# Six looked-up tables instead of four in block 2 of a recommendation tower, with ScalarE's order of work rearranged

## The chip, the cores and the metric

The kernel runs on one core of one Trainium2 chip. The metric is the device time of one execution in microseconds (us); three runs of the kernel before gave 165.83, 166.12 and 166.72 us, median 166.12 us. The profile shown was taken in an execution of its own, of 166.62 us. PE is TensorE (PEld its weight loads), DVE is VectorE, ACT is ScalarE, POOL is GpSimd, SP is SyncE; ACTq and SPq are the DMA issues of ACT and SP.

## What is computed

For each of 512 samples, 32 table rows of 256 floats are looked up, all 496 dot products of pairs of rows are formed, 16 dense features are appended, and a three-layer MLP ends in one number. All is float32.

```
e = stack([tbl_0[ids[:, 0]], ..., tbl_31[ids[:, 31]]], axis=1)     # [512, 32, 256]
z = einsum('bnd,bmd->bnm', e, e)[:, iu, ju]                        # pairs i < j: 496 numbers
h = concatenate([z, dense_ctx], axis=1)                            # [512, 512]
h = maximum(h @ W_top1 + b_top1, 0)                                # 512
h = maximum(h @ W_top2 + b_top2, 0)                                # 256
y = h @ W_top3                                                     # [512, 1]
```

Some tables have 12,500 rows, the others 1,000 or 1,250. The smallest tables fit in SBUF as 8 chunks of 128 rows.

## The kernel before, in words

The samples go in four blocks of 128 (blocks 0 to 3). A **fetch** brings 128 table rows, one to a partition, and feeds a **group** of four samples with 32 fields each. GpSimd issues one indirect DMA (a gather, L382) for each fetch, in order, into a ring of 24 buffers; it waits only for the buffer's last reader. Three fetches (numbers 43, 83 and 109, `SINGLE`) are instead put together from 384 single-row DMAs, of which SyncE issues 320 and ScalarE 64, two behind each pair from pair 10 to 41 (`some_rows`).

`HOTS = (0, 4, 4, 2)` says how many fields of each block are not gathered but **looked up**. Such a table is loaded whole into `hot_sb`; VectorE makes a mask (ids equal to the row number, eight instructions, L634), and TensorE multiplies table by mask: one **unit** is one table for one block, 16 steps (8 chunks times 2 halves of the 256 columns, each step two matmul records, L451), summed in the PSUM bank `hot_ps`. ScalarE copies the bank to `hot_xt` (`copy_looked_up`, L788), and the next unit may start only when that copy is done (`hot_copied`), since there is one bank. With h fields of a block looked up, its 32 groups take 32 - h fetches: each fetch carries fewer fields for its own four samples and, in the columns left over, one field for the last 4h samples of the block. So the last h groups of a block come out of `last_xt`, all together behind its last pair (`gram_last`).

Fetches go in **pairs**: 118 fetches, 59 pairs, pairs 0 to 58. The order is written out by hand in tables indexed by pair. In its pass for pair p TensorE transposes the two fetches of pair p (L400), forms the dot products of pair p-1 (`gram_pair`, L415), then does the steps of a lookup (`LOOKUP_AT`), then pieces of the MLP of a finished block (`MLP_AT`: h1 at L481, h2 at L526, y at L538). VectorE in its pass does the MLP's ReLUs of the pass before, copies the transposed pair out of PSUM (`copy_pair`, L320 and L328), makes a mask where one is due (two passes ahead of the unit), and then copies dot products from PSUM to `z` (`DOTS_AT`, L301 and L308). ScalarE in its pass does ReLUs, then `load_at` (tables, ids, weights), then `move_dots` (four DMAs for each block that rearrange `z`, L753; the first of them waits until both engines have copied the block's dot products), then `copy_looked_up`, then `place` (puts looked-up values beside the transposed ones, L334), then its half of the dots, then two single rows. Behind block 3's groups the MLP of block 3 is done in four sets of 32 samples (`first_sets`, L497, and `add_set`, L507), two of them with their own passes (`SET_AT`, `SUM_AT`).

`DOTS_AT` is computed, not written: a part of the dot products is due two passes after the pass in which its last group's fetch comes in, in pieces of 2, 4 or 8 copies. In the kernel before, the end of block 2 comes out as four copies in pass 43, four in pass 44 and eight in pass 45.

Of the kernel before, what the change touches and what calls it, by code (L numbers as in the profile page):

```python
# [26 lines left out]
BLOCKS = BATCH // BLOCK  # L27
# [2 lines left out]

HOTS = (0, 4, 4, 2)
HOT = max(HOTS)
HOT_CHUNKS = 8
HOT_BATCH = BATCH - BLOCK
UNIT = tuple((l, b) for b in range(BLOCKS - 1) for l in range(HOT - HOTS[b + 1], HOT))
UNITS = len(UNIT)
UNIT_STEPS = HOT_CHUNKS * CHUNKS
MASKS = 3  # L40
# [42 lines left out]
FIRST_IDLE_PASSES = (26, 36)  # L83


SET_AT = {52: 0, 55: 1}
SUM_AT = {56: 0}


def block_of(fetch):  # L90
# [18 lines left out]
def dots_by_pair():  # L109

    at = {}
    for part, (_, end) in enumerate(PARTS[:-1]):
# [9 lines left out]
        for i, piece in enumerate(pieces):  # L122
# [3 lines left out]

DOTS_AT = dots_by_pair()

MOVE_AT = {**{21 + n: ((0, n),) for n in range(MOVES)}, **{35 + n: ((1, n),) for n in range(MOVES)},
           46: ((2, 0), (2, 1)), 47: ((2, 2), (2, 3))}  # L130


def mlp_stages():

    at = {}
    for n in range(2 * N1):
        at.setdefault(26 + n, []).append(("h1", 0, n // 2, n % 2, 2))
    for m in range(N2):
        at.setdefault(35 + m, []).append(("h2", 0, m))
    at.setdefault(38, []).append(("y", 0))  # L140
    for n in range(N1):
        at.setdefault(40 + n, []).append(("h1", 1, n // 2, n % 2, 2))
    for m in range(2, N1):
        at.setdefault(42 + m, []).append(("h1", 1, m, 0, 1))
    for m in range(N2):
        at.setdefault(47, []).append(("h2", 1, m))
    at.setdefault(48, []).append(("y", 1))
    for m in range(N1):
        at.setdefault(48 + m, []).append(("h1", 2, m, 0, 1))
    for m in range(N2):  # L150
        at.setdefault(53, []).append(("h2", 2, m))
    at.setdefault(54, []).append(("y", 2))
    return at


# [3 lines left out]
def lookups_by_pair():  # L159

    at = {}
    pair = 1
    for unit in range(UNITS):
        first = 0
        for steps in (5, 5, 6) if unit in (0, 1, 2, 7) else (3, 3, 3, 3, 4) if unit > 7 else (4, 4, 4, 4):
            at[pair] = (unit, first, first + steps)
            first += steps
            pair += 1
    return at
# [5 lines left out]
FIRST_USE = {l: min(n for n, (table, _) in enumerate(UNIT) if table == l) for l, _ in UNIT}  # L175
UNIT_START = {unit: pair for pair, (unit, first, _) in LOOKUP_AT.items() if first == 0}

LOAD_AT = {1: ("table", 1, 0), 2: ("table", 1, 1), 4: ("table", 2, 0), 5: ("table", 2, 1), 6: ("ids", 1),
           7: ("table", 3, 0), 8: ("table", 3, 1), 9: ("ids", 2),
           **{10 + n: ("w1_packed", n) for n in range(PACKED)}, 16: ("w2",),  # L180
           **{24 + n: ("w1", n) for n in range(SLOTS)}}

# [1 line left out]
def tower_kernel(nc, ids, single_ids, hot_ids, hot_tables, tables, dense, w1, w1_packed, w2, vectors, y):  # L184
    with ExitStack() as ctx:
# [530 lines left out]
        def _(act):  # L716
# [23 lines left out]
            def move_dots(b, n):  # L740
                if n == 0:
                    parts = sum(end <= BLOCK_GROUPS * (b + 1) for _, end in PARTS)
                    act.wait_ge(z_dve, parts)
                    act.wait_ge(z_act, parts)
                samples = slice(BLOCK * b, BLOCK * (b + 1))
                if n < len(ALONE):
                    quad, count, first = ALONE[n]
                    to = z_alone[first:first + count * FOURS, samples]
                else:
                    quad, count, first, to_quad = MOVED[n - len(ALONE)]  # L750
                    first += FIELDS * to_quad
                    to = z[first:first + count, FOURS:SLOTS, samples]
                act.dma_start(to, z[FIELDS * quad:FIELDS * quad + count, 0:FOURS, samples]).then_inc(moved[b], 16)  # L753

            def load_at(pair):
                if pair in LOAD_AT:
                    kind, *what = LOAD_AT[pair]
                    act.wait_ge(transposed, 2 * pair)
                    if kind == "table":
                        load_table(*what)  # L760
                    elif kind == "ids":
                        load_ids(*what)
                    elif kind == "w1_packed":
                        act.dma_start(w1_packed_sb[:, what[0], :], w1_packed[:, what[0], :]
                                      ).then_inc(w1_packed_loaded, 16)
                    elif kind == "w1":
                        act.dma_start(w1_sb[:, what[0], :], w1[:, what[0], :]).then_inc(w1_loaded, 16)
                    else:
                        act.dma_start(w2_sb[:], w2.rearrange("(k p) n -> p k n", p=P)).then_inc(w2_loaded, 16)
# [57 lines left out]

            for pair in range(PAIRS - 1):
                mlp_behind(pair)
                load_at(pair)  # L830
                for b, n in MOVE_AT.get(pair, ()):
                    move_dots(b, n)
                for unit in range(UNITS):
                    if UNIT_END[unit] == pair - 1:
                        copy_looked_up(unit)
                place(pair + 1)
                if pair == 2:
                    act.wait_ge(vec_loaded, 16)
                for part, piece in DOTS_AT.get(pair, ()):
                    dots(part, piece)  # L840
                if pair - 1 in SET_AT:
                    copy_set(SET_AT[pair - 1])
                some_rows(pair)

            part = len(PARTS) - 1
# [100 lines left out]
```

## Time and profile before

| what | value |
|---|---|
| device time, median of 3 runs | 166.12 us |
| device time of the profiled execution | 166.62 us |
| its span, first to last instruction | 164.8 us |
| mean granted TensorE clock | 0.990 |
| PE busy | 145.6 us (88% of the span) |
| PEld busy | 123.3 us (75%) |
| DVE busy | 93.5 us (57%) |
| ACT busy | 52.4 us (32%) |
| POOL busy | 110.1 us (67%) |
| mean DMA rate | 153 GB/s |

The shares are means over the whole span; several engines are busy at once. Pieces of TensorE overlap, so the time that a piece costs is the distance from its start to the next piece's start, not its own duration. In the page's list of the costliest groups a row gives line, engine, operation, what is written and read, the count, then busy time and mean duration of one, then the idle time in front of them with what ended it. POOL is counted busy only for the 0.95 us of each gather, and the 0.30 us between two gathers stand as idle.

### The profile page before, as it was taken

What the parts mean: (1) busy time and instruction counts of PE and PEld (TensorE: products, weight loads), DVE (VectorE), ACT (ScalarE), POOL (GpSimd) and SP (SyncE); (2) the same over time, 40 slices, a digit from 0 to 9 for tenths busy, and PEclk for the clock granted to TensorE, in tenths of its full rate; (3) what the DMA queues carried; (4) which work ended last, traced back from release to release, by engine and by line L of the source; (5) the groups of instructions that cost most, each with busy time, mean ns of one, the idle gap of its engine ahead of it and who ended that gap; (6) DMA issues with size and microseconds to landing.
All of it is one profiled execution on the core that took longest, in us unless ns stands there. A gap on an engine that the chain in (4) does not pass through costs nothing.

```text
span 164.8 us, 7532 instructions
## 1 busy us (share of the span) xinstructions
PE 145.6 (88%) x2978; PEld 123.3 (75%) x2978; DVE 93.5 (57%) x299; ACT 52.4 (32%) x163; POOL 110.1 (67%) x122
## 2 busy tenths in 40 slices
PE   6897999599798694989999999896978999998894
PEld 6895888488587583879998989675857896858473
DVE  2191355277638485395745954775791566649521
ACT  0000311033213242043613631444661343518620
POOL 3777777777777777777777777777777777760000
PEclk9999999999999999999999999999997799999999
DMA  1499699884957434476876434433344334330000
GB/s 38 128 331 338 220 285 287 290 228 153 294 164 232 118 106 125 120 219 191 238 230 178 125 116 113 117 117 104 107 120 129 103 110 119 99 101 30 4 0 0
DMA packets 11218, 25.25 MB, mean 153 GB/s; under 512 B 2926, under 2 KB 4430, under 8 KB 11184
## 3 DMA queue, kind: packets, MB, share of 16 engines
q0 software_dynamic: 5520, 15.08, 31.2%
q10 hardware_dynamic: 4876, 9.25, 17.2%
q1 hardware_dynamic: 788, 0.45, 1.0%
q8 instruction: 23, 0.38, 1.0%
q14 instruction: 11, 0.09, 0.2%
HBM read 24.55 MB, written 0.00 MB: 149 GB/s over the span
## 4 chain that ended last, share of the span: by engine, by line
SPq 52%; PE 23%; issue 13%; DMA 5%; POOL 3%; DVE 3%; ACT 0%
SPq L349 41%; SPq L344 10%; PE xt_ps L400 4%; PE gram_ps L415 4%; POOL rows L382 3%; DMA rows<-tables,idx 2%; PE hot_ps L497 2%; PE dve_ps L526 2%; PE act_ps L526 2%; PE dve_ps L481 2%; PE act_ps L481 2%; DVE z L308 1%; DMA ids_sb<-ids 1%; PE act_ps L507 1%; PE gram_ps L497 1%
## 5 line engine op out<-in xcount | busy, mean ns | idle before, releaser
L382 POOL DMA_INDIRECT rows<-tables,idx x115 | 109.4, 951 | 36.6 <-issue 27.2
L451 PE MATMUL hot_ps<-mask,hot_sb 128*128 128x128 f32 x320 | 45.7, 287 | 2.6 <-ACT hot_xt L788 2.2
L400 PE MATMUL xt_ps<-ident,rows 128*128 128x128 f32 x228 | 38.1, 280 | 10.5 <-DMA rows<-tables,idx 10.3
L451 PEld LDWEIGHTS hot_ps<-mask,hot_sb 128*128 128x128 f32 x320 | 38.6, 191 | 4.3 <-issue 2.8
L400 PEld LDWEIGHTS xt_ps<-ident,rows 128*128 128x128 f32 x228 | 26.7, 143 | 15.8 <-DMA rows<-tables,idx 13.2
L334 ACT COPY xt<-hot_xt 128x64 f32<-128x64 f32 (+1 forms) x43 | 10.2, 237 | 60.6 <-PE gram_ps L415 55.8
L415 PEld LDWEIGHTS gram_ps<-xt 128*32 128x32 f32 x1888 | 20.7, 112 | 10.6 <-issue 9.6
L328 DVE COPY last_xt<-xt_ps 128x64 f32<-128x64 f32 (+3 forms) x44 | 10.9, 249 | 29.8 <-PE xt_ps L400 29.2
L415 PE MATMUL gram_ps<-xt 128*32 128x32 f32 x1888 | 27.2, 199 | 0.6 <-DVE xt L320 0.6
L320 DVE COPY xt<-xt_ps 128x448 f32<-128x448 f32 (+2 forms) x43 | 26.6, 619 | 0.0
L317 DVE COPY xt<-xt_ps 128x512 f32<-128x512 f32 x16 | 11.0, 689 | 21.6 <-PE xt_ps L400 21.6
L301 ACT COPY z<-gram_ps 32x128 f32<-32x128 f32 (+1 forms) x56 | 19.4, 346 | 8.1 <-PE gram_ps L415 7.2
L301 DVE COPY z<-gram_ps 32x128 f32<-32x128 f32 (+1 forms) x56 | 19.2, 343 | 0.9
L634 DVE TENSOR_SCALAR mask<-hot_ids_sb,hot_number 128x128 f32<-128x128 int32 x80 | 16.7, 297 | 0.0
L459 PE MATMUL hot_ps<-ident 128*128 128x128 f32 x62 | 9.5, 326 | 1.6 <-POOL ident L372 1.6
L788 ACT COPY hot_xt<-hot_ps 128x256 f32<-128x256 f32 x10 | 6.2, 620 | 13.5 <-PE hot_ps L451 11.6
L459 PEld LDWEIGHTS hot_ps<-ident 128*128 128x128 f32 x62 | 9.2, 173 | 1.6 <-POOL ident L372 1.6
L308 DVE COPY z<-gram_ps 32x64 f32<-32x64 f32 (+1 forms) x32 | 8.4, 263 | 1.2 <-PE gram_ps L415 0.8
L308 ACT COPY z<-gram_ps 32x64 f32<-32x64 f32 (+1 forms) x32 | 8.5, 266 | 1.7 <-PE gram_ps L415 1.3
L788 ACT ACT_TABLE_LOAD x1 | 1.3, 1283 | 19.0 <-PE xt_ps L400 19.0
L481 PE MATMUL dve_ps<-z,w_packed_sb 128*128 128x128 f32 x48 | 7.3, 286 | 0.0
L481 PE MATMUL act_ps<-z,w_packed_sb 128*128 128x128 f32 x48 | 7.3, 286 | 0.0
(53 smaller groups left out, 88.6 us busy)
## 6 DMA issues: line engine op xcount, KB each, us to landing
single_rows<-tables SPq DMA_DIRECT2D x320, 1.0 KB
hot_sb<-hot_tables ACTq DMA_DIRECT2D x8, 512.0 KB, 5.5
w_sb<-w ACTq DMA_DIRECT2D x8, 256.0 KB
rows<-tables,idx POOLq DMA_INDIRECT x115, 4.4
w_packed_sb<-w_packed ACTq DMA_DIRECT2D x5, 256.0 KB
single_rows<-tables ACTq DMA_DIRECT2D x64, 1.0 KB
hot_ids_sb<-hot_ids ACTq DMA_DIRECT2D x3, 256.0 KB, 4.2
w_sb<-w ACTq DMA_DIRECT2D x1, 512.0 KB, 4.5
```

The lines of the kernel that those rows point to most:

```text
L301: last = copy(z_by_quad[FIELDS * jq:FIELDS * (jq + 1), q, first:end, :].rearrange("p g (h s) -> p g h s", s=FOURS), gram_ps[FIELDS * q:FIE ...
L308: last = copy(z_by_quad[FIELDS * jq:FIELDS * (jq + 1), q, first:end, lo:SLOTS], gram_ps[FIELDS * q:FIELDS * (q + 1), part % 3, 0:end - fir ...
L320: return copy(xt[:, bank, :, places].rearrange("p k l q f -> p (k l) q f")[:, :, :, 0:COLD[b]], xt_ps[:, bank, :, places, 0:OWN[b]].rearra ...
L344: _, starts = nc.values_load_multi_w_load_instructions(row_at[:, lo:hi], engines=[kind], min_val=0, max_val=(tables.shape[0] - 1) * ROW_BYTES,
L349: yield engine.dma_start(single_u8[p:p + 1, at, :], tables_u8[bass.ds(start, ROW_BYTES)]).then_inc(single_landed[at], 16)
L382: pool.indirect_dma_start(rows[:, n % RING, :], None, tables, bass.IndirectOffsetOnAxis(idx[:, fetch:fetch + 1], 0)).then_inc(rows_landed[ ...
L400: last = nc.tensor.transpose(xt_ps[:, fetch // 2 % 2, k, fetch % 2, :], x[:, P * k:P * (k + 1)], ident[:])
L415: last = nc.tensor.matmul(gram_ps[FIELDS * q:FIELDS * (q + 1), part % 3, at, :], x, x, start=(k == 0), stop=(k == CHUNKS - 1))
L451: last = nc.tensor.matmul(hot_ps[:, k, :], hot_sb[:, l, c, P * k:P * (k + 1)], mask[:, unit % MASKS, c, :], start=(c == 0), stop=(c == HOT ...
L459: nc.tensor.transpose(hot_ps[:, 0, :], ident[:], ident[:])
L481: last = nc.tensor.matmul(h1_ps[m], w1_packed_sb[:, s, P * m:P * (m + 1)], z[:, FOURS + s, samples] if s < FOURS else z_alone[:, samples], ...
L634: last = nc.vector.tensor_scalar(mask[:, unit % MASKS, c, :], hot_ids_sb[:, b, l, :], hot_number[:, c:c + 1], None, ALU.is_equal)
```

## The change

Block 2 now looks up six fields (`HOTS = (0, 4, 6, 2)`), so two more tables are loaded and there are twelve units; block 2 takes 26 fetches instead of 28, so there are 116 fetches in 58 pairs, 113 of them gathers. The order of the tables is reversed so that the two new ones come last. `SINGLE`, with fetches 43, 83 and 109, is unchanged. The units are packed closer: units 5 and 7 are done in two passes of eight steps, the others up to unit 9 in 5, 5 and 6 steps; units 8 and 9 end in passes 25 and 28; the last two units (10 and 11, for block 3) still end in passes 33 and 38. The MLP of block 0 starts three passes later (29 instead of 26), that of block 1 one pass earlier (39 instead of 40), that of block 2 one pass earlier (47 instead of 48), and so do the sets. The moves go one pass earlier. In ScalarE's pass, `copy_looked_up`, `place`, the dots and `copy_set` now come in front of `move_dots`, and `load_at` comes behind that.

By the unchanged rule of `DOTS_AT` the end of block 2 now comes out as four copies in pass 43, and twelve (four and eight) in pass 44.

```diff
-HOTS = (0, 4, 4, 2)
+HOTS = (0, 4, 6, 2)
-UNIT = tuple((l, b) for b in range(BLOCKS - 1) for l in range(HOT - HOTS[b + 1], HOT))
+UNIT = tuple((l, b) for b in range(BLOCKS - 1)
+             for l in reversed(range(HOT - HOTS[b + 1], HOT)))
...
-SET_AT = {52: 0, 55: 1}
-SUM_AT = {56: 0}
+SET_AT = {51: 0, 54: 1}
+SUM_AT = {55: 0}
...
-MOVE_AT = {**{21 + n: ((0, n),) for n in range(MOVES)}, **{35 + n: ((1, n),) for n in range(MOVES)},
-           46: ((2, 0), (2, 1)), 47: ((2, 2), (2, 3))}
+MOVE_AT = {**{20 + n: ((0, n),) for n in range(MOVES)}, **{34 + n: ((1, n),) for n in range(MOVES)},
+           44: ((2, 0), (2, 1)), 45: ((2, 2), (2, 3))}
...
-        at.setdefault(26 + n, []).append(("h1", 0, n // 2, n % 2, 2))
+        at.setdefault(29 + n, []).append(("h1", 0, n // 2, n % 2, 2))
     for m in range(N2):
-        at.setdefault(35 + m, []).append(("h2", 0, m))
-    at.setdefault(38, []).append(("y", 0))
+        at.setdefault(38 + m, []).append(("h2", 0, m))
     for n in range(N1):
-        at.setdefault(40 + n, []).append(("h1", 1, n // 2, n % 2, 2))
+        at.setdefault(39 + n, []).append(("h1", 1, n // 2, n % 2, 2))
+    at.setdefault(40, []).insert(0, ("y", 0))
     for m in range(2, N1):
-        at.setdefault(42 + m, []).append(("h1", 1, m, 0, 1))
+        at.setdefault(41 + m, []).append(("h1", 1, m, 0, 1))
     for m in range(N2):
-        at.setdefault(47, []).append(("h2", 1, m))
-    at.setdefault(48, []).append(("y", 1))
+        at.setdefault(46, []).append(("h2", 1, m))
+    at.setdefault(47, []).append(("y", 1))
     for m in range(N1):
-        at.setdefault(48 + m, []).append(("h1", 2, m, 0, 1))
+        at.setdefault(47 + m, []).append(("h1", 2, m, 0, 1))
     for m in range(N2):
-        at.setdefault(53, []).append(("h2", 2, m))
-    at.setdefault(54, []).append(("y", 2))
+        at.setdefault(52, []).append(("h2", 2, m))
+    at.setdefault(53, []).append(("y", 2))
...
-        for steps in (5, 5, 6) if unit in (0, 1, 2, 7) else (3, 3, 3, 3, 4) if unit > 7 else (4, 4, 4, 4):
+        for steps in (8, 8) if unit in (5, 7) else (5, 5, 6) if unit < 10 else (3, 3, 3, 3, 4):
...
-LOAD_AT = {1: ("table", 1, 0), 2: ("table", 1, 1), 4: ("table", 2, 0), 5: ("table", 2, 1), 6: ("ids", 1),
-           7: ("table", 3, 0), 8: ("table", 3, 1), 9: ("ids", 2),
+LOAD_AT = {1: ("table", 4, 0), 2: ("table", 4, 1), 4: ("table", 3, 0), 5: ("table", 3, 1), 6: ("ids", 1),
+           7: ("table", 2, 0), 8: ("table", 2, 1), 9: ("ids", 2),
+           15: ("table", 1, 0), 17: ("table", 1, 1), 18: ("table", 0, 0), 19: ("table", 0, 1),
...
             for pair in range(PAIRS - 1):
                 mlp_behind(pair)
-                load_at(pair)
-                for b, n in MOVE_AT.get(pair, ()):
-                    move_dots(b, n)
                 for unit in range(UNITS):
                     if UNIT_END[unit] == pair - 1:
                         copy_looked_up(unit)
...
                 if pair - 1 in SET_AT:
                     copy_set(SET_AT[pair - 1])
+                for b, n in MOVE_AT.get(pair, ()):
+                    move_dots(b, n)
+                load_at(pair)
                 some_rows(pair)
```

## Rows read from the trace of the kernel before

**Rows 1.** Timeline of POOL: start, duration, line, operation, then the idle time before.

```profile
4.99 0.94 POOL L382 DMA_INDIRECT rows<-tables,idx  x1 [0.30 <-issue]
...
146.58 0.95 POOL L382 DMA_INDIRECT rows<-tables,idx  x1 [0.30 <-issue]
```

**Rows 2.** Who waited for whom: us in total, times, the longest.

```profile
PE xt_ps L400 <- DMA rows<-tables,idx: 10.3, 9, 2.0
PE hot_ps L451 <- ACT hot_xt L788: 2.2, 1, 2.2
```

**Rows 3.** Timeline of TensorE, passes 9 to 12.

```profile
33.49 0.60 PE L400 MATMUL xt_ps<-ident,rows 128*128 128x128 f32 x4
...
35.85 0.60 PE L400 MATMUL xt_ps<-ident,rows 128*128 128x128 f32 x4
...
36.78 1.15 PE L451 MATMUL hot_ps<-mask,hot_sb 128*128 128x128 f32 x8
37.77 0.60 PE L400 MATMUL xt_ps<-ident,rows 128*128 128x128 f32 x4
```

**Rows 4.** Timeline of TensorE: a part of h2, a whole h1, the end of block 1.

```profile
84.30 0.46 PE L415 MATMUL gram_ps<-xt 128*32 128x32 f32 x32
...
85.66 0.94 PE L451 MATMUL hot_ps<-mask,hot_sb 128*128 128x128 f32 x6
...
97.34 1.06 PE L526 MATMUL act_ps<-h,w_sb 128*128 128x128 f32 x8
98.24 0.60 PE L400 MATMUL xt_ps<-ident,rows 128*128 128x128 f32 x4
...
117.66 1.16 PE L481 MATMUL act_ps<-z,w_packed_sb 128*128 128x128 f32 x8
...
118.88 0.60 PE L400 MATMUL xt_ps<-ident,rows 128*128 128x128 f32 x4
```

**Rows 5.** Timeline of TensorE, two starts of units.

```profile
66.03 1.13 PE L451 MATMUL hot_ps<-mask,hot_sb 128*128 128x128 f32 x8 [2.21 <-ACT hot_xt L788]
...
74.16 1.35 PE L451 MATMUL hot_ps<-mask,hot_sb 128*128 128x128 f32 x10 [0.43 <-issue]
```

**Rows 6.** Timeline of ScalarE around passes 21 and 22.

```profile
62.56 1.04 ACTq L753 DMA_DIRECT2D z_alone<-z  x1
...
64.42 0.82 ACTq L753 DMA_DIRECT2D z_alone<-z  x1
65.28 0.61 ACT L788 COPY hot_xt<-hot_ps 128x256 f32<-128x256 f32 x1 [1.34 <-issue]
```

**Rows 7.** Timeline of VectorE around pass 20, mask and dots.

```profile
60.07 1.65 DVE L634 TENSOR_SCALAR mask<-hot_ids_sb,hot_number 128x128 f32<-128x128 int32 x8
61.75 0.77 DVE L301 COPY z<-gram_ps 32x128 f32<-32x128 f32 x2
```

**Rows 8.** Gathers' times from issue to landing: whole trace, then window 120 to 150 us.

```profile
DMA to landing us min/median/max: 3.0/4.4/5.2
...
DMA to landing us min/median/max: 3.4/3.4/3.4
```

**Rows 9.** Timeline of TensorE, the start of pass 43 and the wait in pass 47.

```profile
112.31 0.38 PE L400 MATMUL xt_ps<-ident,rows 128*128 128x128 f32 x2
...
124.42 0.44 PE L400 MATMUL xt_ps<-ident,rows 128*128 128x128 f32 x2 [2.02 <-DMA rows<-tables,idx]
```

**Rows 10.** Timeline of VectorE in passes 45 and 46.

```profile
120.19 2.20 DVE L301 COPY z<-gram_ps 32x64 f32<-32x64 f32 x8
...
122.78 0.65 DVE L320 COPY xt<-xt_ps 128x480 f32<-128x480 f32 x1
```

**Rows 11.** Busy time by stretch: PE, PEld, DVE, ACT, POOL; then clock, DMA share, GB/s.

```profile
124.40:131.20 6.80, 6.78 (x101) 5.97 (x102) 3.15 (x10) 2.07 (x8) 5.26 (x6) 0.75 0.43 125
131.20:151.00 19.80, 19.34 (x449) 14.46 (x447) 12.41 (x40) 8.75 (x32) 12.36 (x14) 1.00 0.34 98
151.00:164.80 13.80, 10.54 (x169) 7.63 (x160) 5.28 (x20) 5.12 (x18) 0.00 (x0) 1.00 0.01 1
```

## Prediction, made before the changed kernel was run

> **What bounds the kernel now.** I read the timeline of POOL first. Gathers leave one behind the other from 4.99 to 146.58 us [rows 1]: 113 steps in 141.6 us, 1.253 us each, never held up for longer than the usual 0.30 us. So POOL is a metronome, and a kernel with two gathers fewer has its last rows 2.5 us earlier. Then the waits of TensorE [rows 2]: it waits for rows in nine places, 10.3 us in all, once for ScalarE's copy of looked-up values, 2.2 us. The last wait for rows ends at 124.42 [rows 9]; from there to 151.0, when it begins the last transposes, TensorE is busy for 26.1 of 26.6 us [rows 11]. The last gather leaves at 146.58 and takes some 3.4 us to land [rows 1, 8], that is 150.0, so at the end TensorE is at least 1 us late for it: the end is set by TensorE's work after the last wait, with the gathers close behind. What comes after 151.0 is a fixed tail of 13.8 us [rows 11]. The two bounds are within a few us of each other over the whole kernel, and the change trades one for the other: it takes 2.5 us from POOL and gives TensorE more work.
>
> So the question is at what time TensorE begins the pass from which nothing holds it up but its own work. Before, that is pass 49 at 131.2; after, with one pair fewer, pass 48 has the same work in front of it: 19.8 us to the last transposes, and the tail [rows 11]. The new span is the start of pass 48 plus 33.6 us.
>
> **The change, part by part.** All costs are distances from start to start. A pass without lookup or MLP costs 0.93 us: 35.85 to 37.77 is 1.92 us, less four lookup steps of 0.99 (36.78 to 37.77), so 0.245 a step, which six steps in 33.49 to 35.85 bear out (2.36 = 0.93 + 6 x 0.24) [rows 3]. A whole h1 costs 1.22 (117.66 to 118.88), a part of h2 0.90, the end of block 1 with its four groups out of `last_xt` 1.36 instead of 0.39, so 0.24 a group [rows 4]; y is four records where h2 has eight, an estimate of 0.5.
>
> Passes 9 to 42 before: 34 x 0.93 = 31.6; 118 lookup steps, 28.9; MLP of block 0 (four h1, two h2, y) 7.2; one and a half h1 of block 1, 1.8; the four groups 1.0. Sum 70.5 us in the 78.8 between 33.49 and 112.31 [rows 3, 9], so 8.3 us of waits, long ones and short. The change adds two units, 32 steps, 7.8 us, and half an h1 of block 1 more in this stretch, 0.4: 78.7 us. With no wait at all, pass 43 would begin at 33.5 + 78.7 = 112.2. So the two lookups fill just the holes that the gathers left.
>
> The waits that stay. (a) Looked-up copies. The next unit comes 0.93 us behind the end of the last, and the copy takes 0.61 [rows 6], so any 0.2 us by which ScalarE is late shows when TensorE is never idle otherwise. In front of the copy ScalarE has, from the pass before, the place, two dots copies, and a load or move that the change has put behind the dots. Before, a unit that ended in a pass with dots cost 0.43, and one behind moves 2.21 [rows 5]. That 2.21 came from the moves: issue of 1.04 from 62.56, again 0.82 from 64.42, and only then the copy at 65.28 [rows 6]. The new order puts the copy ahead of the moves of its own pass, but not ahead of those of the pass before. Unit 6 ends in pass 20, in which the first move of block 0 is now; it has to wait for VectorE's last dots of that block, which stand behind a mask of 1.65 from pass 19 and 2 x 0.77 of dots [rows 7]. I count VectorE from the transposes of pass 19: copy to 1.4, mask to 3.0, dots to 3.8, pair 20's copy to 4.6, dots to 5.4; ScalarE issues the move until 6.5, two single rows until 7.1, copies until 7.75, and unit 7 begins at 7.9 instead of at 5.4 (two passes of 2.36 and 2.14, and 0.93): 2.5 us. Nothing below 0 is possible here, and above it is bounded by rows of the same kind; I take 2.5. The six other changes of unit between 5 and 11 have eight or six steps in their last pass, which gives ScalarE 0.5 to 0.9 us more than the four steps in front of the 0.43; bounds 0 to 0.43 each, I take 0.2, 1.1 in all with rounding. (b) Gathers: once TensorE runs behind them they are landed; four more loads of 512 KB go out in passes 15 to 19. The landing times lie between 3.0 and 5.2 us, 3.4 in the quiet last part [rows 8], so a gather can come up to 1.8 us later while they run; the passes behind have no slack to win it back, bounds 0 to 1.8. I take 0, because TensorE in passes 16 to 18 is already up to 2 us behind them by the sum, and keep 0.5 on the high side of the rounding. Pass 43 then begins at 112.2 + 2.5 + 1.1 = 115.8, against 112.3 before.
>
> Pass 43 itself has six groups out of `last_xt`, 0.93 + 1.44 + 1.22: pass 44 begins at 119.4. Call that C. Pass 44 is 0.93 + 1.22, pass 45 is 0.93, so TensorE would form the dots of pair 45 at C + 3.6. They need VectorE's copy of pair 45, and VectorE now has twelve dots copies between its copies of pairs 44 and 45. Eight take 2.20 [rows 10], so twelve 3.3. VectorE: copy of 44 until C + 1.4, dots until 4.7, then the ReLU of h1 and the copy of 45, which took from 122.39 to 123.43 before [rows 10]: until 5.8, and 0.1 until TensorE goes on. Before, only eight copies stood there, one pass later, and TensorE was waiting for rows anyway, 2.02 us to 124.42 [rows 9]: that cover is gone, since at C + 3.6 = 123.0 its rows are in. A wait of 2.3 us, with ScalarE in the same place: its twelve end at C + 4.7 too, then come two moves of 1.8 (like 62.56 and 64.42 [rows 6]), the place, two more moves, until C + 8.3. Behind VectorE's copy: dots 0.39, two parts of h2 1.8, pass 47 begins at C + 8.1; 0.93, y 0.5, h1 1.22: pass 48 begins at C + 10.8 = 130.2. Its h1 needs the moves landed by C + 9.6, 1.3 us behind their issue; between 0 and 2.6 us could be lost there (the small end of the landing rows, 3.0, less a part for the issue of 0.95, is the nearest). I take 0 and keep 1.3.
>
> Masks (two more, 1.65 each) and the wider places and copies lie on VectorE and ScalarE beside TensorE, except where named. The loads behind the dots instead of in front are late by under a pass, and their first readers come four passes or more after: nothing.
>
> **The sum.** 130.2 + 33.6 = 163.8 us of span, 1.0 less than 164.8. The profiled execution took 166.62, 1.8 more than its span, so 165.6; the median of the runs shown is 0.5 below the profiled one, so 165.1 us.
>
> **A clock rule.** Between 124.4 and 131.2 the granted clock is 0.75 on average, 1.00 before and after [rows 11]: half of that stretch, some 3.4 us, was at 1.2 GHz instead of 2.4, and it began shortly after the wait of 2.02 us. It costs between 0 and 1.7 us and is in the 131.2 that I compare with; my sum for pass 48 has none of it. The Trainium skill, "TensorE: Matmul & The Clock Gate", section "Part 1: The HAM clock gate", says that the throttled state is the default and only activity releases it, so that pauses are paid for twice. By that rule the new wait of 2.3 us would bring a slow stretch of its own; without it none. The earlier wait of 2.21 us at 66.03 [rows 5] was followed by none, and between 66 and 124 the changed kernel is busier than the one before, so I give it the smaller chance.
>
> **The rivals.**
> 1. TensorE is less late than I think: no copy is late, the move is not in the way of unit 7. Without those 3.6 us pass 48 would begin at 126.6, 4.6 us earlier than its counterpart before, and then the gathers bind, which are 2.5 us earlier: span 162.3, time 163.6. For it: 8.3 us of waits before, against 8.2 us of new work. Against it: the holes lie before the work that would fill them.
> 2. The half clock comes too, behind the wait of pass 46: 1.5 us more, 166.6, no change. For it the clock row, against it the wait at 66.03.
> 3. The other side: changes of unit. Seven follow each other with TensorE never idle. If the six that I cost at 0.2 cost 0.6 instead (0.43 is measured with room to spare on TensorE, 2.21 behind moves [rows 5]), pass 43 begins 2.4 us later and everything after it: span 166.2, time 167.5, slower. It decides from 0.17 us more at each: that eats the 1.0 us. For it: ScalarE's loads now stand behind the dots, right in front of the next copy. Against it: the longer last passes.
> 4. That the change does not do what it says, because the gathers hide it: POOL is not late anywhere, so two fewer must end it 2.5 us earlier; no chance of its own.
>
> **How the numbers follow.** Forecast 0.46, with its own range 164.0 to 166.3 (1.1 less if half of the stall of unit 7 is not there, 1.3 more if the moves land late). Rival 1 0.23, rival 2 0.14, rival 3 0.17. A change of 0.5% or 0.8 us is about what a measurement can tell from none: faster is below 165.3, slower above 166.9. Faster: 0.27 of the forecast and all of rival 1, 0.50. Slower: rival 3 and 0.03 of rival 2, 0.20. The same: 0.30. The range goes from 163.2 to 167.5, which leaves out the lower part of rival 1 and the upper of 3.
>
> **What would show it.** Timeline of POOL: 113 gathers, the last at 144.1. Timeline of TensorE: pass 43 at 115.8, pass 44 at 119.4, a wait of 2.3 us for VectorE's `xt` copy in front of the dots of pair 45, pass 48 at 130.2; a wait of some 2.5 us for ScalarE's `hot_xt` at the start of unit 7, in pass 21, and under 0.3 at the other units. Waits of TensorE for rows fall from 10.3 us to under 7. No granted clock under 1 after 20 us. The prediction is wrong if pass 48 begins before 128.5 or after 132, if no wait for `xt` stands at pass 46, or if ScalarE's copies at several units are late.

## The result: slower, and the profile after

The changed kernel takes 168.9 us (median of 20 runs, 166.96 to 170.25) where the kernel before, beside it, takes 166.35 (20 runs, 165.53 to 168.2). The ratio is 1.0114, 95% interval 1.0083 to 1.0146: it is slower by more than the 0.5% that can be told from nothing. This ratio, like all that follow, leaves out executions of over 1.5% above the fastest of their kernel, so it is smaller than the quotient of the two medians, 1.015. The forecast was 165.1 us with a range up to 167.5, and 0.20 for slower. The same kernel run again on another chip, called the control below, came out at 1.0082 (1.0043 to 1.0122).

The execution profiled with the first result took 169.83 us (span 167.9) and is called the first profile; the control's profile, with 168.96 us (span 167.1), is nearer to the median. Where the two differ I say so.

The page of the control: in the row of TensorE's clock two stretches, not one, are below full speed.

```profile
span 167.1 us, 7669 instructions
PE 151.8 (91%) x3038; PEld 131.0 (78%) x3038; DVE 96.1 (58%) x313; ACT 53.9 (32%) x164; POOL 108.4 (65%) x120
PEclk9999999999999999599999999999998799999999
```

POOL did what was foreseen. Timeline of POOL in the first profile, the last gather (146.58 in [rows 1]):

```profile
144.43 0.94 POOL L384 DMA_INDIRECT rows<-tables,idx  x1 [0.30 <-PE xt_ps L402]
```

2.15 us earlier, 2.5 foreseen, 113 gathers. The waits of TensorE in the control, in us, times, the longest:

```profile
PE xt_ps L402 <- DMA rows<-tables,idx: 4.1, 5, 1.3
PE hot_ps L453 <- ACT hot_xt L790: 2.8, 2, 2.4
PE gram_ps L417 <- DVE xt L322: 2.6, 2, 2.1
```

The waits for rows have fallen from 10.3 to 4.1 us [rows 2]: the two lookups fill the holes that the gathers left. But there are two long waits now, for ScalarE's copy of looked-up values and for VectorE's copy of a pair. Timeline of TensorE in the control around the first of them, passes 21 and 22 (start, duration, operation, then the idle time before):

```profile
62.81 0.46 PE L417 MATMUL gram_ps<-xt 128*32 128x32 f32 x32
65.64 2.47 PE L453 MATMUL hot_ps<-mask,hot_sb 128*128 128x128 f32 x16 [2.37 <-ACT hot_xt L790]
67.91 1.06 PE L402 MATMUL xt_ps<-ident,rows 128*128 128x128 f32 x4
```

Pass 21's dots (the products of `gram_pair`) are done at 63.3, the unit begins at 65.64, and then its eight steps take 2.27 us instead of 1.9 and the next transposes 0.99 instead of 0.53. ScalarE in the same stretch shows why the copy is late: the last dots, a move that waits for VectorE's dots and takes 1.04 us to issue, two single rows, and only then the copy.

```profile
61.40 0.78 ACT L303 COPY z<-gram_ps 32x128 f32<-32x128 f32 x2
62.98 1.04 ACTq L755 DMA_DIRECT2D z_alone<-z  x1
64.11 0.73 ACTq L351 DMA_DIRECT2D single_rows<-tables  x2
64.88 0.62 ACT L790 COPY hot_xt<-hot_ps 128x256 f32<-128x256 f32 x1 [2.70 <-issue]
```

It is the picture of [rows 6], one pass earlier. That the move waits for VectorE shows in both profiles. In the control VectorE's last dots of block 0 end at 62.94. In the first profile they stand behind the mask, and the move behind them:

```profile
59.36 1.65 DVE L636 TENSOR_SCALAR mask<-hot_ids_sb,hot_number 128x128 f32<-128x128 int32 x8
...
62.61 0.77 DVE L303 COPY z<-gram_ps 32x128 f32<-32x128 f32 x2
63.41 1.03 ACTq L755 DMA_DIRECT2D z_alone<-z  x1
```

Timeline of VectorE in the control around pass 46, which answers to [rows 10], TensorE's behind it to [rows 9]: twelve dots copies in 3.33 us, then a ReLU, then the copy of pair 45, for which TensorE waits.

```profile
122.70 3.33 DVE L303 COPY z<-gram_ps 32x64 f32<-32x64 f32 x12
126.07 0.35 DVE L656 TENSOR_SCALAR h<-dve_ps,vec_sb 128x128 f32<-128x128 f32 x1
126.43 0.65 DVE L322 COPY xt<-xt_ps 128x480 f32<-128x480 f32 x1
```

TensorE in the same passes, up to the start of pass 48 at 133.54:

```profile
127.14 0.46 PE L417 MATMUL gram_ps<-xt 128*32 128x32 f32 x32 [2.15 <-DVE xt L322]
127.53 1.22 PE L528 MATMUL act_ps<-h,w_sb 128*128 128x128 f32 x8
128.54 1.92 PE L528 MATMUL dve_ps<-h,w_sb 128*128 128x128 f32 x8
130.25 1.06 PE L402 MATMUL xt_ps<-ident,rows 128*128 128x128 f32 x4
...
133.54 0.60 PE L402 MATMUL xt_ps<-ident,rows 128*128 128x128 f32 x4
```

The second part of h2 takes 1.71 us here (128.54 to 130.25), the first 1.01. By stretch (PE, PEld, DVE, ACT, POOL busy, then granted clock, DMA share, GB/s), the control shows a mean granted clock of 0.64 after the first wait and 0.86 around the second, and then the two stretches of [rows 11] again, to a tenth of a microsecond:

```profile
65.70:70.40 4.70, 4.70 (x56) 4.30 (x57) 0.76 (x2) 0.25 (x1) 3.47 (x5) 0.64 0.42 118
121.30:133.50 12.20, 10.05 (x186) 8.69 (x185) 7.92 (x27) 6.13 (x24) 9.15 (x11) 0.86 0.40 113
133.50:153.35 19.85, 19.39 (x448) 14.52 (x447) 12.41 (x40) 8.74 (x32) 8.84 (x10) 1.00 0.25 74
153.35:167.10 13.75, 10.45 (x170) 7.57 (x160) 5.19 (x20) 5.04 (x18) 0.00 (x0) 1.00 0.01 3
```

(1 - 0.64) x 2 x 4.70 is 3.4 us, and (1 - 0.86) x 2 x 12.2 is 3.4 us: two stretches at 1.2 GHz, each as long as the one before the change. They began at 67.0 and 128.5, 1.4 us behind the end of each wait.

The first profile has only one such stretch, from 66.0 to 69.4. Its wait for the copy of pair 45 is the same, 2.16 us, but the clock held behind it, and TensorE waited for the moves of block 2 instead. TensorE's timeline, and the stretch from pass 44 to pass 48:

```profile
133.15 1.13 PE L483 MATMUL act_ps<-z,w_packed_sb 128*128 128x128 f32 x8 [0.97 <-DMA z<-z]
```

```profile
122.30:134.40 12.10, 8.83 (x187) 7.41 (x186) 8.03 (x27) 5.85 (x22) 9.09 (x10) 1.00 0.44 121
```

### The profile page after: what moved, and what is told of

The parts are those of the page before. It is cut to its first block, busy times and chain, and to the rows that moved or that the text cites. A ratio compares the mean times of both kernels' runs of the same rounds, so it can differ in the third digit from the quotient of the medians.

```text
span 167.9 us, 7669 instructions
## 1 busy us (share of the span) xinstructions
PE 150.5 (90%) x3038; PEld 129.4 (77%) x3038; DVE 96.7 (58%) x313; ACT 53.9 (32%) x164; POOL 108.6 (65%) x120
## 4 chain that ended last, share of the span: by engine, by line
PE 60%; POOL 12%; DVE 8%; DMA 7%; issue 7%; ACTq 3%; ACT 2%; POOLq 0%
PE hot_ps L453 19%; POOL rows L384 12%; PE gram_ps L417 11%; PE xt_ps L402 11%; PE act_ps L483 5%; DMA rows<-tables,idx 5%; PE dve_ps L483 4%; DVE z L303 3%; PE hot_ps L499 2%; PE act_ps L528 2%; PE dve_ps L528 2%; DMA z<-z 2%; DVE xt L322 2%; ACTq L351 1%; DVE z L310 1%
## 5 line engine op out<-in xcount | busy, mean ns | idle before, releaser
L384 POOL DMA_INDIRECT rows<-tables,idx x113 | 107.8, 954 | 36.0 <-issue 28.7
L453 PE MATMUL hot_ps<-mask,hot_sb 128*128 128x128 f32 x384 | 54.4, 291 | 2.6 <-ACT hot_xt L790 2.6
L453 PEld LDWEIGHTS hot_ps<-mask,hot_sb 128*128 128x128 f32 x384 | 47.3, 197 | 4.4 <-DVE mask L636 2.3
L402 PE MATMUL xt_ps<-ident,rows 128*128 128x128 f32 x224 | 35.7, 276 | 5.2 <-DMA rows<-tables,idx 5.2
L330 DVE COPY last_xt<-xt_ps 128x64 f32<-128x64 f32 (+4 forms) x43 | 11.4, 264 | 32.3 <-PE xt_ps L402 31.4
L417 PEld LDWEIGHTS gram_ps<-xt 128*32 128x32 f32 x1856 | 20.1, 112 | 12.2 <-issue 9.2
L336 ACT COPY xt<-hot_xt 128x32 f32<-128x32 f32 (+2 forms) x42 | 10.4, 246 | 54.7 <-PE gram_ps L417 50.0
L322 DVE COPY xt<-xt_ps 128x448 f32<-128x448 f32 (+3 forms) x42 | 25.6, 609 | 0.0
L636 DVE TENSOR_SCALAR mask<-hot_ids_sb,hot_number 128x128 f32<-128x128 int32 x96 | 20.4, 301 | 0.0
L790 ACT COPY hot_xt<-hot_ps 128x256 f32<-128x256 f32 x12 | 7.5, 621 | 23.8 <-PE hot_ps L453 21.1
L483 PEld LDWEIGHTS act_ps<-z,w_packed_sb 128*128 128x128 f32 x48 | 6.1, 191 | 1.5 <-issue 1.5
```

The costliest lines, as they stand in the source:

```text
L322: return copy(xt[:, bank, :, places].rearrange("p k l q f -> p (k l) q f")[:, :, :, 0:COLD[b]], xt_ps[:, bank, :, places, 0:OWN[b]].rearra ...
L330: return copy(to[:, :, :, field:field + count].rearrange("p k s f -> p k f s"), ps)
L384: pool.indirect_dma_start(rows[:, n % RING, :], None, tables, bass.IndirectOffsetOnAxis(idx[:, fetch:fetch + 1], 0)).then_inc(rows_landed[ ...
L402: last = nc.tensor.transpose(xt_ps[:, fetch // 2 % 2, k, fetch % 2, :], x[:, P * k:P * (k + 1)], ident[:])
L417: last = nc.tensor.matmul(gram_ps[FIELDS * q:FIELDS * (q + 1), part % 3, at, :], x, x, start=(k == 0), stop=(k == CHUNKS - 1))
L453: last = nc.tensor.matmul(hot_ps[:, k, :], hot_sb[:, l, c, P * k:P * (k + 1)], mask[:, unit % MASKS, c, :], start=(c == 0), stop=(c == HOT ...
```

## The experiments

All ratios are to the kernel before, run on the same chip in the same rounds. Two theories went in. **A**: TensorE loses its time at a few named places, where something else is late (the copy at unit 7, the pile of twelve dots copies, the moves behind them), each with a half clock possibly behind it; without those the change would gain. **B**: two more lookups are simply too much work for TensorE, and a wait that is taken away comes back elsewhere.

**The pile of dots alone.** Part 5 goes out in one piece in pass 43, so that pass 44 has eight copies, not twelve.

```diff
         elif end == BLOCK_GROUPS * (BLOCKS - 1) - 8:
-            first, pieces = ready + 2, ((0, 4), (4, 8))
+            first, pieces = ready + 2, ((0, 8),)
```

> The changed kernel with the dots of block 2's end dealt out as eight copies in pass 43 and eight in pass 44, instead of four and twelve. Theory A (TensorE lost time at three places: the late copy at unit 7 with a half clock behind it, the pile of twelve dots copies, the moves landing late): TensorE's wait for VectorE's xt copy in pass 46 falls from 2.16 us by four copies of 0.275 to about 1.0, the moves start 1.1 us earlier and the wait of 0.97 for them goes or stays under 0.2; pass 48 and the end 1.1 to 2.1 us earlier, ratio to the kernel before about 1.000 instead of 1.011. Theory B (TensorE simply has too much work with two more lookups, waits move about): within 0.3 us of the changed kernel, ratio 1.01.

Measured: 167.81 us, ratio 1.0065 (1.0036 to 1.0094). The wait in pass 46, in TensorE's timeline:

```profile
126.21 0.46 PE L417 MATMUL gram_ps<-xt 128*32 128x32 f32 x32 [0.90 <-DVE xt L322]
```

2.15 has become 0.90, as much as was expected. The ratio is 0.5% under 1.0114, some 0.8 us, but only 0.2% under the control's, and its interval overlaps both: by itself this run shows no gain for certain, and the ratio of 1.000 that A expected is outside the interval. A wait of 1.0 us in the middle of y in pass 47 came up behind it. The profile puts it down to "issue"; in the kernel with both edits the same wait, 0.83 us, is put down to ScalarE's ReLU of h2. What the split is worth shows better in the third run below.

**The first move alone.** Block 0's moves in passes 21 to 24 again.

```diff
-MOVE_AT = {**{20 + n: ((0, n),) for n in range(MOVES)}, ...
+MOVE_AT = {**{21 + n: ((0, n),) for n in range(MOVES)}, ...
```

> The changed kernel with block 0's four moves in passes 21 to 24, as before the change, instead of 20 to 23; ScalarE's new order stays. Theory A: unit 6 is now copied in front of the first move, so the wait of 2.19 us at the start of unit 7 (pass 21) falls under 0.4, no half clock follows at 66 us, and pass 43 begins 3.4 to 3.8 us earlier than 117.6, at about 114; the end is 3 us earlier or a little less where fetches bind: ratio 0.99 to 0.995. Theory B: other waits take its place in passes 22 to 28 and pass 43 begins after 116.5; ratio 1.005 or more. Rival on the clock: the half clock is not tied to that wait and comes elsewhere, then only 2 us.

Measured: 165.33 us, ratio 0.9942 (0.9914 to 0.9969). TensorE in pass 21:

```profile
63.58 0.46 PE L417 MATMUL gram_ps<-xt 128*32 128x32 f32 x32
64.02 2.02 PE L453 MATMUL hot_ps<-mask,hot_sb 128*128 128x128 f32 x16
65.88 0.60 PE L402 MATMUL xt_ps<-ident,rows 128*128 128x128 f32 x4
```

No wait at unit 7, no half clock in the whole profile, pass 43 at 114.3 instead of 117.2 in the control. (A wait of 2.03 us for VectorE's copy in pass 46 is still there, with the clock at 1.00 behind it.) One number in the table of moves is worth 1.4 to 1.7% of the kernel, and it alone turns the change into a gain. B's bound of 1.005 is outside the interval.

**Both.** The two edits together, called the kernel with both repairs below.

> Both edits in the changed kernel: dots eight and eight, block 0's moves from pass 21. Theory A: the two gains add up until the gathers bind, which are 2.5 us earlier than before: span 162 to 162.8 against 164.8 before, ratio to the kernel before 0.984 to 0.988. Theory B: 1.00 or above.

Measured: 164.33 us, ratio 0.9868 (0.9836 to 0.990), just where A put it. The gains add up: 1.0114 less 0.0049 and 0.0172 is 0.989. Against the run with the move alone, on the same chip, the split is worth 0.7%, and the two intervals do not meet (0.9836 to 0.990 here, 0.9914 to 0.9969 there). The execution profiled here took 167.38 us, 3 us over the median, and had a half clock from 129.8 to 133.2, behind waits of 0.83 and 0.84 us only.

**Something to do while it waits.** The changed kernel with 18 transposes of the identity in front of the wait.

```diff
+                if pair == 21:
+                    for _ in range(18):
+                        nc.tensor.transpose(dve_ps[:, 0, :], ident[:], ident[:])
                 if pair in LOOKUP_AT:
                     look_up(*LOOKUP_AT[pair])
```

> The changed kernel with 18 transposes of the identity (results unused) in front of unit 7 in pass 21, where TensorE waits 2.19 us for ScalarE's copy; they take about 2.0 us. Theory on the clock (the half clock of 3.4 us from 66 us follows from that wait): the unit still starts at about 66.0, but the clock stays at 1.00 there, the eight steps take 1.9 us instead of 3.5, and pass 43 begins 1.6 us earlier, the end 1.6 us earlier or 1.0 % less than the changed kernel. Rival (the half clock comes whatever TensorE does there): no change, or 0.1 us later.

Measured: 167.87 us, ratio 1.0061 (1.0027 to 1.0095). Timeline of TensorE in pass 21 (the mean clock behind it was 0.64 in the control):

```profile
63.33 2.18 PE L564 MATMUL dve_ps<-ident 128*128 128x128 f32 x18
65.90 2.02 PE L453 MATMUL hot_ps<-mask,hot_sb 128*128 128x128 f32 x16 [0.39 <-ACT hot_xt L793]
67.76 0.60 PE L402 MATMUL xt_ps<-ident,rows 128*128 128x128 f32 x4
```

By stretch, right behind the wait, and around pass 46:

```profile
65.90:70.40 4.50, 4.50 (x67) 4.29 (x68) 0.76 (x2) 0.25 (x1) 3.36 (x4) 1.00 0.47 132
126.80:131.00 4.20, 4.20 (x54) 3.85 (x53) 0.73 (x3) 0.81 (x3) 3.13 (x4) 0.59 0.44 120
```

The unit starts when it did, the clock stays at 1.00 and the eight steps take 1.86 us; pass 43 comes at 115.6, 1.6 us before the control's. One profile could be luck, but the mean granted clocks say the same: 6 of this kernel's 11 executions are at 1.00, against 2 of the changed kernel's 34. So the half clock at that place does hang on the idle engine. But the end gained only 0.2 to 0.5% where 1.0% was expected: the intervals of this kernel and of the control overlap, and this execution had a half clock after the wait of pass 46 (0.59), as the control had. The six executions at 1.00 took 167.2 to 168.2 us, median 167.6. So even with no half clock at all this kernel is slower than the one before, and 2.5 us above the forecast. What the half clock at unit 7 is worth at the end stays open between 0.3 and 1.6 us.

**Without most of the new lookups' work.** Both repairs, and of units 8 and 9 only 6 of 16 steps each, so two fields of block 2 are partial sums.

```diff
                     k, c = divmod(step, HOT_CHUNKS)
+                    if unit in (8, 9) and c not in (0, HOT_CHUNKS // 2, HOT_CHUNKS - 1):
+                        continue
```

> The kernel with both repairs (dots eight and eight, block 0's moves from pass 21), and of the two new units of block 2 (8 and 9) only 6 of 16 steps each are computed, so the looked-up values of two fields in block 2 are partial sums; copies, masks and loads stay. 20 steps of 0.245 us are gone, 4.9 us. Theory A (the two lookups fill holes, what is left is TensorE's work up to some 2 us above the gathers): pass 43 begins 3 to 4.9 us earlier than at 114.9, then TensorE waits for fetches again and the end gains only 1 to 2.5 us on the kernel with both repairs: ratio 0.972 to 0.982. Theory B (TensorE's work sets the end all through): all 4.9 us come back at the end, ratio 0.958.

Measured: 164.28 us, ratio 0.9856 (0.9812 to 0.990), against 0.9868 with all steps. 4.9 us of TensorE's work taken away gives 0.1%, far from B's 0.958, and also less than A's 1 to 2.5 us. TensorE by stretch: where the steps are missing it is idle for 3.0 of 16 us, and after it as busy as ever.

```profile
66.00:82.00 16.00, 13.04 (x326) 10.73 (x327) 11.92 (x40) 6.57 (x19) 12.03 (x14) 1.00 0.60 179
82.00:113.40 31.40, 30.82 (x677) 27.15 (x675) 18.64 (x58) 12.04 (x37) 23.78 (x26) 1.00 0.50 149
```

Pass 43 begins at 113.4, with all steps (the later profile of that kernel) at 113.6. The steps of units 8 and 9 stand where fetches would be waited for, and cost nothing once no copy is late. That rules out B's account of the work; that a wait which is taken away partly comes back elsewhere is true of the end of block 2, as the first run and the spread one below show.

**The new order of ScalarE's pass, alone, in the kernel before.**

```diff
                 mlp_behind(pair)
-                load_at(pair)
-                for b, n in MOVE_AT.get(pair, ()):
-                    move_dots(b, n)
...
                     copy_set(SET_AT[pair - 1])
+                for b, n in MOVE_AT.get(pair, ()):
+                    move_dots(b, n)
+                load_at(pair)
                 some_rows(pair)
```

> The kernel before, with ScalarE's new order alone (copy, place, dots, then moves, then loads, then single rows); all tables of passes as before. Theory A: the wait of 2.21 us at 66.0 (unit 6 behind the copy that stood behind two moves) falls to about 1.3 or less since only the first move of pass 21 is in front of the copy then; TensorE meets the fetches again at 106 us, so almost nothing of it reaches the end: ratio 0.996 to 1.002. Rival (the order itself costs, since loads and moves issued behind the dots push the next copy): ratio 1.005 or more, with waits of TensorE for hot_xt at several units.

Measured: 166.65 us, ratio 1.0012 (0.9978 to 1.0047). The wait at unit 6 fell from 2.21 to

```profile
65.43 1.13 PE L451 MATMUL hot_ps<-mask,hot_sb 128*128 128x128 f32 x8 [1.35 <-ACT hot_xt L788]
```

and none of it reaches the end, as A said. The order neither pays nor costs by itself.

**The old order, with both repairs.** Loads and moves in front of the copy again; the moves of blocks 1 and 2 in passes 35 to 38 and 45, 46.

```diff
-MOVE_AT = ... 34 + n: ((1, n),) ... 44: ((2, 0), (2, 1)), 45: ((2, 2), (2, 3))
+MOVE_AT = ... 35 + n: ((1, n),) ... 45: ((2, 0), (2, 1)), 46: ((2, 2), (2, 3))
...
                 mlp_behind(pair)
+                load_at(pair)
+                for b, n in MOVE_AT.get(pair, ()):
+                    move_dots(b, n)
...
-                for b, n in MOVE_AT.get(pair, ()):
-                    move_dots(b, n)
-                load_at(pair)
                 some_rows(pair)
```

> The kernel with both repairs, but ScalarE's pass in the old order, loads and moves in front of the copy; the moves of blocks 1 and 2 are a pass later in the table (35 and 45, 46), which is where they stood in time. Theory A (it is where the moves stand against the copies of units that counts): the copy of unit 6 in pass 21 stands behind the first move again, a wait of about 2 us at unit 7, a half clock behind it in most runs; ratio 1.000 to 1.005 against 0.987 with both repairs. Rival (the order is of no account once the moves are in pass 21): 0.987.

Measured: 166.96 us, ratio 0.9996 (0.9955 to 1.0036) against 0.9868. The copy stands behind the move's 1.04 us and starts when that is issued:

```profile
63.51 1.04 ACTq L755 DMA_DIRECT2D z_alone<-z  x1
64.59 0.62 ACT L790 COPY hot_xt<-hot_ps 128x256 f32<-128x256 f32 x1 [1.63 <-issue]
```

TensorE's timeline at that unit:

```profile
65.36 2.02 PE L453 MATMUL hot_ps<-mask,hot_sb 128*128 128x128 f32 x16 [1.48 <-ACT hot_xt L790]
```

1.48 us, not 2, and no half clock in this execution; 8 of the 12 executions are at 1.00, so a half clock "in most runs" was wrong too. The ratio is just below A's range. The eight at 1.00 have a median of 166.2 us, those of the kernel with both repairs, on other chips, 164.15; the profiled spans are 164.1 and 162.8. So the wait costs 1.3 to 2 us with no half clock. The edit also puts block 1's and block 2's moves one pass later; in TensorE's timelines the distance to the later profile of the kernel with both repairs is 2.4 us at unit 7, 1.7 all through passes 34 to 38, where block 1's moves are, 1.5 at pass 43 and 1.3 at pass 48, so nothing was lost at those moves. The same order that is worth nothing in the kernel before is worth about 1.3% where TensorE has few holes left, provided that the moves are not a pass too early.

**Block 2's end over three passes.** Both repairs, part 6 in pieces of four in passes 44 and 45, block 2's moves in 45 and 46, its h1 in 48 to 51.

```diff
         elif end == BLOCK_GROUPS * (BLOCKS - 1):
-            first, pieces = ready + 2, ((0, 8),)
+            first, pieces = ready + 2, ((0, 4), (4, 8))
...
-           44: ((2, 0), (2, 1)), 45: ((2, 2), (2, 3))}
+           45: ((2, 0), (2, 1)), 46: ((2, 2), (2, 3))}
...
-        at.setdefault(47 + m, []).append(("h1", 2, m, 0, 1))
+        at.setdefault(48 + m, []).append(("h1", 2, m, 0, 1))
```

> The kernel with both repairs, and block 2's end spread further: part 6 in four and four copies in passes 44 and 45, the moves of block 2 in passes 45 and 46, its h1 in passes 48 to 51. Theory A: the waits of TensorE in passes 46 to 48 (0.9 for xt, 0.8 for the moves, 0.8 for ScalarE's h2) go, and with them most of the half clocks at 126 to 130: 1 to 2.5 us off the end, ratio 0.975 to 0.982. Rival (the waits move to the next pass, h2 of block 2 or the sets behind it): 0.985 or above.

Measured: 164.99 us, ratio 0.9916 (0.9881 to 0.9951): no gain, rather the rival. The waits for `xt` and for the moves shrank to 0.5 and 0.2 us, and one of 1.8 us for ScalarE's ReLU of h2 took their place, which stands behind the four moves on ScalarE.

**Three kernels on one chip.** The changed kernel, the one with both repairs, and the spread one.

> The changed kernel as it is, beside the kernel with both repairs on one chip. Theory A: 1.009 to 1.014 against the kernel before, and 2.0 to 2.7 % over the kernel with both repairs. In the profile a wait of about 2.2 us for the looked-up copy in pass 21 and one of about 2.2 us for xt in pass 46, whichever of them a half clock follows.

Measured: 168.86 us, ratio 1.0082 (1.0043 to 1.0122), both waits and a half clock behind each, as shown above.

> The kernel with both repairs once more, for an undisturbed profile and a closer interval. Theory A: ratio 0.984 to 0.990 again, span 162.0 to 162.9, pass 43 at about 114.5, pass 48 at 128 to 129.2, no half clock before the output. If the first result was a matter of the chip, 0.992 or more.

Measured: 164.4 us, ratio 0.9881 (0.9834 to 0.9928), span 162.8. The two results agree, so the gain is not a matter of the chip. ScalarE's timeline around unit 7: the copy at 62.21, the move behind it at 63.68.

```profile
62.21 0.62 ACT L790 COPY hot_xt<-hot_ps 128x256 f32<-128x256 f32 x1
63.68 1.04 ACTq L755 DMA_DIRECT2D z_alone<-z  x1
```

TensorE's timeline there, and the start of pass 48:

```profile
62.62 0.46 PE L417 MATMUL gram_ps<-xt 128*32 128x32 f32 x32
63.00 2.05 PE L453 MATMUL hot_ps<-mask,hot_sb 128*128 128x128 f32 x16
...
129.20 0.60 PE L402 MATMUL xt_ps<-ident,rows 128*128 128x128 f32 x4
```

> The kernel with both repairs and block 2's end spread over three passes, once more, beside it on one chip. Measured before on another chip: 0.9916 against 0.9868. If spreading costs (the rival, since a wait of 1.8 us for ScalarE's h2 copy came up behind it), it is 0.2 to 0.5 % over the kernel with both repairs here too; if that was the chip, the two are within 0.2 %.

Measured: 164.41 us, ratio 0.9912 (0.9877 to 0.9947). The medians of the two are the same, the intervals of their ratios overlap: the spreading makes no difference that these runs can tell. The version with both repairs stands as the one that beats both kernels, by 1.2 to 1.3% and 2.0 to 2.5%.

## Why the prediction was wrong, step by step

- **The frame held.** The end is the start of pass 48 plus 33.6 us: 133.54 + 33.6 is 167.1, the span of the control; the first profile's 134.34 gives 167.9. What moved is pass 48: 130.2 foreseen, 133.5 measured.
- **The stall at unit 7** was put at 2.5 us and measures 2.37 (2.19 in the first profile), by the chain given: VectorE's mask and dots, the move, two rows, the copy. Right: size and mechanism. Taking it away, and the half clock behind it, gives 1.4 to 1.7% (the run with the move in pass 21).
- **The half clock is the step that failed first.** The sum put nothing for it; it was made a rival with a chance of 0.14, for one place and with "no change" as its end, because the wait of 2.21 us at 66.03 before had none behind it, and because the changed kernel is busier. Measured: it came behind the wait at unit 7 in both profiles (67.0 to 70.4 in the control, 66.0 to 69.4 in the first) and behind that of pass 46 in one. In the control pass 43 begins at 117.2 instead of 115.8, 1.4 us late; in the run with the transposes, where the clock held, it began at 115.6, as the sum had it. From pass 44 to 48 the control takes 12.3 us instead of 10.8, 1.5 us more. That is 2.9 of its 3.3 us. The comparison with 66.03 was one case, and the half clock from 126.0 in the same trace was the opposite case, so the likeliest forecast should have had a price for one behind each of two new waits of over 2 us. The Trainium skill, "TensorE: Matmul & The Clock Gate", section "Part 1: The HAM clock gate", says that the throttled state is the default and activity releases it. At unit 7 the trace agrees: 1.00 with the wait filled, 0.64 with it empty. That any wait of 2.3 us brings a slow stretch was the prediction's own reading, and the profiles bear it out in part only: it held for seven waits of this length out of ten (last section).
- **The half clock is not the whole.** Where it stayed away, other terms stood in its place: the first profile had a clock of 1.00 from pass 44 to 48 and still took 12.0 us for them, and the executions with the transposes at 1.00 took 167.6 us in the median, 2.5 us over the forecast. The terms below are the likely ones there; none of these executions was profiled, so how the 2.5 us divide is not shown.
- **Pass 43** was put at 3.6 us and took 4.1 (4.7 in the first profile). The six groups out of `last_xt` were priced from the end of block 1, 0.24 each; they took 2.0 us, 0.34 each. The term was some 0.5 us too small, and why these groups take longer is not shown; a further 0.6 in the first profile is idle time with no releaser, and stays open.
- **The pile of twelve** was put at a wait of 2.3 us and measures 2.15 and 2.16. Right; splitting it is worth 0.7%, some 1.2 us, once the first move stands right.
- **The moves of block 2**: cost 0 taken, 0 to 2.6 given. 0.97 us in the first profile, none in the control, where a half clock held up the h2 in front of them; that this is what covered them is argued, not shown. The forecast chose the low end of its own bounds without a row for it; with the clock at 1.00 every profile that has the moves in passes 44 and 45 shows a wait there (0.97, 0.39, 0.55, 0.84, 0.85 and 0.71 us).
- **The other changes of unit**: 1.1 us in all was taken; the control has 0.5 us beside unit 7, at the start of unit 10. (The change to unit 11 has four steps in front of it, not eight or six, but no wait of 0.3 us stands there.) Rival 3, the slower one, named these and not the clock: right sign by chance, wrong mechanism.
- **The gathers** were right (113, 2.15 us earlier, waits for rows down to 4.1), and so was that the lookups fill holes: in the kernel with both repairs 4.9 us of their work is worth 0.1%.

So the two waits were foreseen with their causes and sizes, and the answer, a gain of 1.0 us, was wrong, since the sum took nothing for the clock behind them and nothing for the moves behind the second, and too little for pass 43. Between a gain and a loss lay one number in a hand-written table: the first move one pass too early, in front of the next copy.

## What to carry to other kernels

When work is poured into an engine's holes, what was hidden there becomes visible: look for every helper that hands that engine a buffer, and count what stands in front of it on its own queue at that pass, DMA issues at their full length (here 0.8 to 1.0 us for one that rearranges SBUF). A rule that places work by table must be read out again after the table's sizes change: `DOTS_AT` put twelve copies in one pass without a line of it being edited. And price a new wait of TensorE twice: once for itself, and once, with a chance, for the clock behind it. The first price is the surer one: in the old order with both repairs it cost 1.3 to 2 us at the end in executions whose clock never fell.

## What the runs showed of the hardware

The thirteen profiles have ten waits of TensorE of 2.0 to 2.6 us. Seven of them had a stretch of some 3.4 us at half clock, which began between 0.1 us before the wait's end and 1.6 us after it; three had none (at 66.03 before the change, at 128.20 in the first profile, at 124.04 with the move in pass 21). Of the two profiles of the changed kernel, one had it behind both waits, one behind the first alone. Two more half clocks came without a wait of that length: from 129.8 in the first profile with both repairs, behind waits of 0.83 and 0.84 us, and from 27.4 in the kernel without most of the new lookups' work, behind one of 1.83 us. What decides between the cases is not shown.

The mean granted clock of an execution and its time go together only roughly. Of the 22 executions of the changed kernel on its first chip, the twelve at 0.98 take 167.9 to 170.3 us; of the nine at 0.99, seven take 167.0 to 168.0 and two 169.7 and 169.8; the one at 1.00 takes 167.65. With both repairs 8 of 13 are at 1.00. Executions at 1.00 of one kernel still spread over 1.0 us (with the transposes) and 2.2 us (old order), so the clock is a part of the spread at most.
